# Four layers over eight batches: share row over the whole stack, products moved, keys before queries

## The chip, the cores and the metric
The kernel runs on one core of a Trainium2 chip. The metric is the device time of one execution in microseconds (us). All times below are us unless marked ns. The engines are PE (TensorE, matmul), DVE (VectorE), ACT (ScalarE), POOL (GpSimd) and SP (SyncE), which issues every DMA.

## The reference, cut to what matters
Four residual layers run on `x` of (8, 512, 512), for each of 8 batches:

```
x = x + einsum(T[fwd_steps - 1], x)                        # L0
x = x + x @ weight[subject].T + bias[subject]              # L1
q = ((side + b_self) @ Wq + bq)                            # L2, 16 heads of 32
k = ([x + b_prev, side + b_self] @ Wk + bk), v = ([x, side] @ Wv + bv)
score_prev = q @ k[:512].T * SCALE (masked by length)
score_self = (q * k[512:]).sum(-1) * SCALE                 # one own key per query
w = softmax([score_prev, score_self])
x = x + (w[:-1] @ v[:512] + w[-1] * v[512:]) @ Wo + bo
x = x + x @ W3[cat] + b3                                   # L3
```

Each query therefore attends to 512 keys and to one key of its own, whose weight multiplies its own value. That weight is what the diff calls the share of the own key.

## The kernel before, in words
Matrices are split into a high and a low part of the type fp32r, and a 128x128x512 product is three matmuls (high by high, high by low, low by high: lines 407, 408, 409). The text calls such a triple a product; a unit is four of them, for one bank of 512 columns (`gb0` or `gb1`, in turn).

There is one body for each batch (`body(i, last)` on each engine); bodies 1 to 6 are a hardware loop, bodies 0 and 7 are written out. A body does L1, the first projections and the values; then the attention in `G` = 4 groups of four heads; then the tail, which is the output projection (`l2_out`, ordered by `out_order`), and L3 (`l3_order`). The products of L0 for the next batch run inside the fourth group.

A group g on PE is written out by hand:
- eight `max_tile` (L566, two matmuls each, into `sc0` and `sc1` in turn). DVE reduces each to maxima (L1106). A product of a projection stands between two tiles (the tuple `between`), some more behind the last (`tail`). Ahead of the fourth tile stands `begin_sums(g - 1)` (L648), which starts the denominators of the group before in the bank `ms` with the own key's share.
- `sums(g - 1)` (L640) adds the probabilities of the group before, which POOL has added up in three steps (L957, `all_ready`); `self_scores` (L592); two products (`ahead`); `transpose_rows` (L602); two products (`behind`).
- eight `prob_tile` (L582): the scores again, transposed; ACT takes their exponentials into `probs` (L790). Tile t waits for exponential t - 2, since two `sc` banks take turns. Four products stand in between (`within`), as do `weigh(g, 0..3)` (L622), which multiply probabilities by values, and `spread_self` (L611), which spreads the own key's weight over the heads.

`max_tile(g, 0)` waits for two stacks, `qst[.., g % 2]` and `kst[.., g % 2]`, which SP fills by SBUF to SBUF copies of 256 KB each: `q_hi` twice, `q_lo` once, `k_hi` twice, `k_lo` once, and for g < 2 also the mask row and four rows named picks. SP's queue is in order. The stacks have 109 rows in use: 96 for the three stacked parts, a mask row, four rows for the maxima, and eight for the weights of the own key in a high and a low part. The stationary matrix `selw_r` is zero in rows 0 to 100 and picks the eight last ones.

The projections of group g + 1 are made in group g: the key unit, then the query unit, then the own value, then the own key. `k_lo` is made by DVE (`split_k`, L1096) from the bank of the key unit; the own-value unit writes that bank next, so its first product, which is the first of `ahead`, waits for `k_split`. In the fourth group the units are those of L0 for the next batch: there `sum_x1(i + 1, m)` (L1059) takes the bank of unit m, and `x1_low` (L1063) on DVE with `x1_next_block` (L810) on ACT split the sum. The second block of `l2_out` waits for `sum_x1(i + 1, 3)`.

Of the kernel before, what the change touches and what calls it, by code (L numbers as in the profile page):

```python
# [35 lines left out]
C = D // P  # L36
DH = 32
G = 4
# [23 lines left out]
def build(nc, x_blk, xT, Tt, w1_blk, b1, seqT, wq, wk, wv, wo, bq, bk, bv, bo, b_prev, b_self,  # L62
          w3_blk, b3, steps, subjects, lengths, cats, consts, sels, selw, iota, out):
    with ExitStack() as ctx:
# [168 lines left out]
        def _(sp):  # L233
# [51 lines left out]
            def fill(i, g):  # L285
                s, group = g % 2, G * i + g
                ready, split, freed = group + 1, group + 1, TILES * (group - 1) if g else C * (i + 1)
                if not isinstance(i, int):
                    ready, split, freed = sp.lower_val(ready), sp.lower_val(split), sp.lower_val(freed)
                wait(sp, sp_ready if g else x2_sum, freed)  # L290
                stack(qst, s, q_hi, (0, 2), qhi_ready, ready, qst_in[s])
                stack(qst, s, q_lo, (1,), q_split, split, qst_in[s])
                if g < 2:
                    fill_row(qst, ROW_MASK, s, masks[B:B + 1, :], qst_in[s])
                    sp.dma_start(kst[ROW_LESS:K_ALL, s].bitcast(F32),
                                 picks.rearrange("a (h n) -> a h n", h=HG)).then_inc(kst_in[s], 16)
                    fill_row(kst, ROW_MASK, s, masks[bass.ds(i, 1), :], kst_in[s])

            def fill_k(i, g):
                ready = split = G * i + g + 1  # L300
# [4 lines left out]

            def body(i, last):
                fill(i, 0)
                fill_k(i, 0)
                if at_start(i):
                    for n in range(C):  # L310
                        load(wo[n], raw_shared(3, n), w_lo, C + n + 1)
                fill(i, 1)
                fill_k(i, 1)
                if at_start(i):
                    for part in range(2):
                        sp.wait_ge(w_lo, 3 * C)
                        sp.dma_start(wo_parts[part], at_s[:, part].bitcast(F32)).then_inc(wo_kept, 16)
                if not last:
                    used, value = (w_lo, 2 * C) if at_start(i) else (w3_lo, C * (i - 1))
                    for m in range(2):  # L320
                        load_xb(i + 1, m, used, value + m + 1)
                    for kc in range(2, C):
                        load_t(i + 1, kc, used, value + kc + 1)
                fill(i, 2)
                fill_k(i, 2)
                if not last:
                    for kc in range(2):
                        load_t(i + 1, kc, xb_lo, C * (i + 1) + kc + 1)
                fill(i, 3)
                fill_k(i, 3)  # L330
                if at_start(i):
                    sp.wait_ge(wo_kept, 32)
                if not last:
                    for m in range(2):
                        load_xt(i + 1, m, t_lo, C * (i + 1) + m + 1)
                    for m in range(2, C):
                        load_xb(i + 1, m, t_lo, C * (i + 1) + m + 1)
                sp.wait_ge(gemm_ready, units(i) + U_L0)
                for part in range(2):
                    sp.dma_start(wo_s[:, part].bitcast(F32), wo_parts[part]).then_inc(wo_in, 16)  # L340
                if not last:
                    for m in range(2, C):
                        load_xt(i + 1, m, xb_lo, C * (i + 1) + m + 1)
                c = index(2, i, 0, 31)
                wait(sp, out_ready, C * i)
                sp.dma_start(bcol[:, B3], flat(b3[bass.ds(c, 1)])).then_inc(b3_in, 16)
                for m in range(C):
                    if m == C - 1 and not last:
                        load_w1(i + 1)
                        load_seq(i + 1, range(C))  # L350
                    used, value = (w3_lo, C * (i - 1) + m + 1) if last else (x1_lo, C * (i + 1) + m + 1)
                    load(flat(w3_blk[bass.ds(c, 1), m]), raw_w3(i, m, last), used, value)
                for m in range(1, C):
                    sp.wait_ge(out_ready, C * i + m + 1)
                    for block_m in ((1, 0) if m == 1 else (m,)):
                        sp.dma_start(flat(out[bass.ds(i, 1), block_m]), xres[:, block_m]).then_inc(out_kept[block_m], 16)
# [47 lines left out]
        def _(pe):  # L404
# [115 lines left out]

            def out_order(step):

                for m, kc in ([(m, kc) for m in range(2, C) for kc in range(C - 1)] + [(m, C - 1) for m in range(C)]):
                    step(m, kc)

            def l3_order(step):
# [5 lines left out]
            def body(i, last):  # L532
# [112 lines left out]
                def begin_sums(g):  # L645

                    pe.wait_ge(u_ready, G * i + g + 1)
                    pe.matmul(ms[:, :], selw_r[ROW_MASK:K_SELF, :], qst[ROW_MASK:K_SELF, g % 2, 0, :], start=True,  # L648
                              stop=False, tile_position=(ROW_MASK, 0))

                def sums(g):

# [9 lines left out]

                usual = ((1, 1, 1, 1, 1, 1, 0), 2, 2, 2, (1, 1, 1, 1))
                closing = ((0, 0, 0, 0, 0, 0, 0), 0, 0, 0, (1, 1, 1, 1))
                shares = (usual, usual, usual, closing if last else usual)
                beside_next(C)
                for g in range(G):
# [17 lines left out]
                    prob_tile(g, 2)  # L687
                    beside_next(within[1])
                    prob_tile(g, 3)
                    prob_tile(g, 4)  # L690
                    beside_next(within[2])
                    prob_tile(g, 5)
                    weigh(g, 0)
                    weigh(g, 1)
# [27 lines left out]
        def _(act):  # L722
# [89 lines left out]
            def body(i, last):  # L812
# [61 lines left out]
                for g in range(G):  # L874
# [5 lines left out]
                        project_q_hi(i, g + 1)  # L880
                    elif not last:
                        x_hi_block(i + 1, 2)
                        x1_next_block(i + 1, 0)
                    if g:
                        reciprocal(i, g - 1)
                    self_weight(i, g)
# [12 lines left out]
                    for t in range(TILES):  # L899
                        prob_tile(i, g, t)  # L900
                        if g == G - 1 and not last and t == 5:
                            x1_next_block(i + 1, 1)
                            x1_next_block(i + 1, 2)
                reciprocal(i, G - 1)
                attended(i, G - 1)
                if not last:
# [113 lines left out]
        def _(dve):  # L1020
# [148 lines left out]
            def body(i, last):  # L1169
# [23 lines left out]
                for g in range(G):  # L1193
                    for t in range(TILES):
                        max_tile(i, g, t)
                        if t == 5 and g < G - 1:
                            split_k(i, g + 1)
                        if t == 4 and g == G - 1 and not last:
                            sum_x1(i + 1, 0)
                    negative_max(i, g)  # L1200
                    self_argument(i, g)
                    split_self(i, g)
# [12 lines left out]
                            t_block(i + 1, kc)  # L1215
                    if g == G - 1 and not last:
                        sum_x1(i + 1, 2)
                        x1_low(i + 1, 0)
                        x1_low(i + 1, 1)
                    weigh_self(i, g)  # L1220
                    if g == G - 1 and not last:
                        x1_low(i + 1, 2)
                    if g < G - 1:
                        self_product(i, g + 1)
                    add_self(i, g)
                if not last:
                    sum_x1(i + 1, 3)
                normalise(i, G - 1)
                attended_lo(i, G - 1)
                if not last:  # L1230
# [92 lines left out]
```

## Time and profile before

| what | us |
|---|---|
| median of 3 runs (lowest, highest) | 1377.05 (1376.1, 1378.09) |
| the profiled execution | 1375.96 |
| its span, first to last instruction | 1374.1 |
| PE busy in the span | 1329.6 (97%) |
| DVE, ACT, POOL busy | 750.1, 588.9, 566.4 |
| mean granted PE clock | 0.995 of full |
| a body, from first tile to first tile (body 3) | 167.46 |
| its four groups | 26.71, 27.05, 27.08, 27.56 |

PE's busy time counts a matmul from its start to its modelled end, and matmuls overlap, so what a matmul costs is read from the distance between starts: about 0.23 for 512 columns in a stream.

### The profile page before, as it was taken

What the parts mean: (1) busy time and instruction counts of PE and PEld (TensorE: products, weight loads), DVE (VectorE), ACT (ScalarE), POOL (GpSimd) and SP (SyncE); (2) the same over time, 40 slices, a digit from 0 to 9 for tenths busy, and PEclk for the clock granted to TensorE, in tenths of its full rate; (3) what the DMA queues carried; (4) which work ended last, traced back from release to release, by engine and by line L of the source; (5) the groups of instructions that cost most, each with busy time, mean ns of one, the idle gap of its engine ahead of it and who ended that gap; (6) DMA issues with size and microseconds to landing.
All of it is one profiled execution on the core that took longest, in us unless ns stands there. A gap on an engine that the chain in (4) does not pass through costs nothing.

```text
span 1374.1 us, 18418 instructions
## 1 busy us (share of the span) xinstructions
PE 1329.6 (97%) x6368; PEld 907.1 (66%) x6368; DVE 750.1 (55%) x1019; ACT 588.9 (43%) x855; POOL 566.4 (41%) x240
## 2 busy tenths in 40 slices
PE   6999999999999999999999999999999999999988
PEld 5666568665786557856587565875668666686645
DVE  4376654566445665446553475535754467535653
ACT  4345532454325534254443434434453344523443
POOL 4145550456405554056340663316623265323442
PEclk9999999999999999999999999999999999999989
DMA  6565533564336632466235652355534546343350
GB/s 205 126 140 77 146 116 48 87 90 125 115 47 103 90 122 99 62 104 126 71 108 68 108 137 77 87 68 92 137 107 73 82 62 145 99 78 48 54 130 31
DMA packets 68888, 133.65 MB, mean 97 GB/s; under 512 B 10911, under 2 KB 11039, under 8 KB 66480
## 3 DMA queue, kind: packets, MB, share of 16 engines
q1 hardware_dynamic: 68856, 133.24, 46.7%
q8 instruction: 19, 0.31, 0.1%
q14 instruction: 13, 0.11, 0.0%
HBM read 72.34 MB, written 10.54 MB: 60 GB/s over the span
## 4 chain that ended last, share of the span: by engine, by line
PE 78%; DVE 7%; issue 5%; DMA 4%; POOL 2%; ACT 2%; SPq 2%; DVEq 0%; ACTq 0%; POOLq 0%
PE gb L407 16%; PE gb L408 15%; PE gb L409 15%; PE sc L566 8%; PE sc L582 7%; PE pv L622 5%; DVE mx L1106 4%; DMA kst<-k_lo 4%; PE ms L640 3%; PE pv L592 2%; PE sc L407 1%; PE sc L408 1%; PE sc L409 1%; ACT probs L790 1%; POOL probs L957 1%
## 5 line engine op out<-in xcount | busy, mean ns | idle before, releaser
L957 POOL TENSOR_TENSOR probs<-probs 128x2048 f32<-128x2048 f32 x80 | 366.3, 4592 | 216.8 <-ACT probs L790 214.9
L1106 DVE TENSOR_REDUCE mx<-sc 128x2 f32<-128x1024 f32 x256 | 301.9, 1222 | 127.9 <-PE sc L566 127.9
L790 ACT ACTIVATE probs<-sc 128x1024 f32<-128x1024 f32 x256 | 246.4, 1023 | 53.4 <-PE sc L582 48.6
L954 POOL TENSOR_TENSOR q_lo<-q_f,q_hi 128x512 fp32r<-128x512 f32 x24 | 31.0, 1292 | 402.6 <-ACT q_f L744 402.6
L566 PE MATMUL sc<-kst,qst 97*128 97x512 f32 x512 | 170.2, 414 | 20.0 <-DVE mx L1106 10.7
L582 PE MATMUL sc<-qst,kst 101*128 101x512 f32 x512 | 163.0, 423 | 2.2 <-DVE qst L1140 1.2
L566 PEld LDWEIGHTS sc<-kst,qst 97*128 97x128 f32 x512 | 90.3, 189 | 77.8 <-issue 35.5
L582 PEld LDWEIGHTS sc<-qst,kst 101*128 101x128 f32 x512 | 84.8, 189 | 78.1 <-ACT probs L790 55.1
L622 PE MATMUL pv<-probs,v_sb 128*32 128x512 f32 x1024 | 123.1, 598 | 0.0
L1147 DVE TENSOR_TENSOR vself<-ms,vself 128x512 f32<-128x512 f32 x32 | 22.0, 689 | 172.1 <-PE ms L611 172.1
L752 ACT ACTIVATE k_hi<-gb,bcol 128x512 fp32r<-128x512 f32 x32 | 22.1, 689 | 166.5 <-PE gb L409 162.0
L941 POOL TENSOR_TENSOR qst<-raw,kst 128x512 fp32r<-128x512 f32 x32 | 41.7, 1322 | 123.2 <-ACT kst L732 123.2
L775 ACT ACTIVATE ms<-ms 128x512 f32<-128x512 f32 x32 | 18.6, 582 | 115.2 <-PE ms L640 115.2
L622 PEld LDWEIGHTS pv<-probs,v_sb 128*32 128x32 f32 x1024 | 26.6, 108 | 61.9 <-ACT probs L790 38.4
L739 ACT ACTIVATE q_hi<-gb,bcol 128x512 fp32r<-128x512 f32 x32 | 22.0, 687 | 105.9 <-PE gb L409 102.5
L1078 DVE SCALAR_TENSOR_TENSOR xres<-gb,bcol,xres 128x512 f32<-128x512 f32 x48 | 35.4, 750 | 54.0 <-PE gb L409 54.0
L1063 DVE TENSOR_TENSOR qst<-raw,kst 128x512 fp32r<-128x512 f32 x28 | 46.3, 1654 | 31.9 <-ACT kst L810 31.9
L407 PE MATMUL gb<-x_s,wblk 128*128 128x512 f32 x128 | 53.5, 418 | 8.1 <-DVE x_s L1023 8.1
L828 ACT ACTIVATE x_s<-sc 128x512 fp32r<-128x512 f32 x32 | 19.2, 599 | 95.7 <-DVE sc L1070 95.7
L407 PE MATMUL gb<-ts_s,wv_s 128*128 128x512 f32 x128 | 53.6, 419 | 0.0
L407 PE MATMUL gb<-ts_s,wq_s 128*128 128x512 f32 x128 | 50.6, 396 | 3.0 <-POOL ts_s L967 3.0
L763 ACT ACTIVATE v_sb<-gb 128x512 f32<-128x512 f32 x32 | 19.1, 598 | 79.4 <-PE gb L409 79.4
(156 smaller groups left out, 2807.4 us busy)
## 6 DMA issues: line engine op xcount, KB each, us to landing
qst<-q_hi SPq DMA_DIRECT2D x64, 256.0 KB
kst<-k_hi SPq DMA_DIRECT2D x64, 256.0 KB
ts_s<-wo_parts SPq DMA_DIRECT2D x16, 1024.0 KB, 7.0
raw<-in_w_blk SPq DMA_DIRECT2D x36, 256.0 KB, 2.7
raw<-in_Tt SPq DMA_DIRECT2D x32, 256.0 KB, 7.1
qst<-q_lo SPq DMA_DIRECT2D x32, 256.0 KB
kst<-k_lo SPq DMA_DIRECT2D x32, 256.0 KB
out_t<-xres SPq DMA_DIRECT2D x32, 256.0 KB, 2.0
```

The lines of the kernel that those rows point to most:

```text
L407: pe.matmul(dst, lhs(0), rhs(0), start=start, stop=False)
L408: pe.matmul(dst, lhs(0), rhs(1), start=False, stop=False)
L409: return pe.matmul(dst, lhs(1), rhs(0), start=False, stop=stop)
L566: mm = pe.matmul(sc[t % 2][:, j], qst[0:K_MAX, slot, h0 + j, cols(c)], kst[0:K_MAX, slot, h0 + j, :], start=True, stop=True)
L582: mm = pe.matmul(sc[t % 2][:, j], kst[0:K_ALL, slot, h0 + j, cols(c)], qst[0:K_ALL, slot, h0 + j, :], start=True, stop=True)
L622: mm = pe.matmul(pv[row:row + DH, :], v_sb[:, c, P * g + row:P * g + row + DH], probs[:, c, h], start=(c == 0), stop=(c == C - 1), tile_po ...
L640: mm = pe.matmul(ms[row:row + DH, :], ones, probs[:, c, h], start=False, stop=last_part, tile_position=(0, row))
L790: act.activation(probs[:, t // 2, 2 * (t % 2):2 * (t % 2) + 2], sc[t % 2][:, :, :], ACT.Exp).then_inc(probs_ready, 1)
L941: pool.tensor_tensor(dst, raw[:, slot], hi_part.bitcast(F32), ALU.subtract).then_inc(ready, 1)
L957: pool.tensor_tensor(probs[:, c], probs[:, c], probs[:, other], ALU.add).then_inc(ready, 1)
L1063: dve.tensor_tensor(x1l[:, m], raw[:, m], x1h[:, m].bitcast(F32), ALU.subtract).then_inc(x1_lo, 1)
L1106: dve.tensor_reduce(mx[:, c, h0:h0 + 2], sc[t % 2][:, :, :], AX.X, ALU.max).then_inc(red_ready, 1)
```

## The change
Five things are changed; the number of products and of their matmuls is the same.
1. `begin_sums` multiplies rows 0 to 108 of the stack in one 109-row matmul, where it used a 13-row tile at row 96.
2. One product goes from `tail` to the place between the seventh and the eighth maximum tile, and one goes from between the fifth and sixth probability tile to ahead of the fifth.
3. SP sends the mask rows first, then (for g > 0) the keys, then the queries.
4. On DVE `split_k` and `sum_x1(i + 1, 0)` go behind the eighth reduction; `sum_x1(i + 1, 3)` goes ahead of `add_self`; three `x1_low` go behind it. On ACT `x1_next_block(i + 1, 0)` joins the other two behind the sixth exponential.
5. `out_order` takes the last step of output block 0 one product earlier.

```diff
@@ fill (SP)
                 wait(sp, sp_ready if g else x2_sum, freed)
-                stack(qst, s, q_hi, (0, 2), qhi_ready, ready, qst_in[s])
-                stack(qst, s, q_lo, (1,), q_split, split, qst_in[s])
                 if g < 2:
                     fill_row(qst, ROW_MASK, s, masks[B:B + 1, :], qst_in[s])
                     sp.dma_start(kst[ROW_LESS:K_ALL, s].bitcast(F32),
                                  picks.rearrange("a (h n) -> a h n", h=HG)).then_inc(kst_in[s], 16)
                     fill_row(kst, ROW_MASK, s, masks[bass.ds(i, 1), :], kst_in[s])
+                if g:
+                    fill_k(i, g)
+                stack(qst, s, q_hi, (0, 2), qhi_ready, ready, qst_in[s])
+                stack(qst, s, q_lo, (1,), q_split, split, qst_in[s])
@@ body (SP): the calls behind fill(i, 1), fill(i, 2), fill(i, 3)
-                fill_k(i, 1)
-                fill_k(i, 2)
-                fill_k(i, 3)
@@ out_order
-                for m, kc in ([(m, kc) for m in range(2, C) for kc in range(C - 1)] + [(m, C - 1) for m in range(C)]):
+                for m, kc in ((2, 0), (2, 1), (2, 2), (3, 0), (3, 1), (0, 3), (3, 2), (1, 3), (2, 3), (3, 3)):
@@ begin_sums
-                    pe.matmul(ms[:, :], selw_r[ROW_MASK:K_SELF, :], qst[ROW_MASK:K_SELF, g % 2, 0, :], start=True,
-                              stop=False, tile_position=(ROW_MASK, 0))
+                    pe.matmul(ms[:, :], selw_r[0:K_SELF, :], qst[0:K_SELF, g % 2, 0, :], start=True, stop=False)
@@ body (PE)
-                usual = ((1, 1, 1, 1, 1, 1, 0), 2, 2, 2, (1, 1, 1, 1))
+                usual = ((1, 1, 1, 1, 1, 1, 1), 1, 2, 2, (1, 1, 1, 1))
                     prob_tile(g, 3)
+                    beside_next(within[2])
                     prob_tile(g, 4)
-                    beside_next(within[2])
                     prob_tile(g, 5)
@@ body (ACT), fourth group
                         x_hi_block(i + 1, 2)
-                        x1_next_block(i + 1, 0)
...
                         if g == G - 1 and not last and t == 5:
-                            x1_next_block(i + 1, 1)
-                            x1_next_block(i + 1, 2)
+                            for m in range(3):
+                                x1_next_block(i + 1, m)
@@ body (DVE)
                         max_tile(i, g, t)
-                        if t == 5 and g < G - 1:
-                            split_k(i, g + 1)
-                        if t == 4 and g == G - 1 and not last:
-                            sum_x1(i + 1, 0)
+                    if g < G - 1:
+                        split_k(i, g + 1)
+                    elif not last:
+                        sum_x1(i + 1, 0)
                     negative_max(i, g)
...
                     if g == G - 1 and not last:
                         sum_x1(i + 1, 2)
-                        x1_low(i + 1, 0)
-                        x1_low(i + 1, 1)
                     weigh_self(i, g)
-                    if g == G - 1 and not last:
-                        x1_low(i + 1, 2)
                     if g < G - 1:
                         self_product(i, g + 1)
+                    elif not last:
+                        sum_x1(i + 1, 3)
                     add_self(i, g)
                 if not last:
-                    sum_x1(i + 1, 3)
+                    for m in range(3):
+                        x1_low(i + 1, m)
```

## Rows read from the trace of the kernel before

**Rows 1.** The page: busy times, and the chain that ended last, by engine.
```profile
PE 1329.6 (97%) x6368; PEld 907.1 (66%) x6368; DVE 750.1 (55%) x1019; ACT 588.9 (43%) x855; POOL 566.4 (41%) x240
PE 78%; DVE 7%; issue 5%; DMA 4%; POOL 2%; ACT 2%; SPq 2%; DVEq 0%; ACTq 0%; POOLq 0%
```
**Rows 2.** Groups by shape: line, tiles, count, busy, mean ns, idle before, releasers.
```profile
L566 PE MATMUL sc<-kst,qst 97*128 97x512 f32 x512 | 170.2, 414 | 20.0 <-DVE mx L1106 10.7 <-DMA kst<-k_lo 8.3 <-issue 0.9
```
**Rows 3.** Timeline of PE, body 3, second group: start, length, operation, idle before.
```profile
595.74 0.73 PE L566 MATMUL sc<-kst,qst 97*128 97x512 f32 x2 [1.42 <-DMA kst<-k_lo]
...
599.11 0.40 PE L409 MATMUL gb<-x_s,wk_s 128*128 128x512 f32 x1
599.44 0.50 PE L648 MATMUL ms<-qst,sel_r 13*128 13x512 f32 x1
599.86 0.73 PE L566 MATMUL sc<-kst,qst 97*128 97x512 f32 x2
600.43 0.40 PE L407 MATMUL gb<-x_s,wk_s 128*128 128x512 f32 x1
...
604.25 0.73 PE L566 MATMUL sc<-kst,qst 97*128 97x512 f32 x2 [0.15 <-DVE mx L1106]
...
606.29 1.06 PE L640 MATMUL ms<-probs,cst 128*32 128x512 f32 x8
...
608.20 0.48 PE L407 MATMUL gb<-ts_s,wv_s 128*128 128x512 f32 x1
...
617.00 1.92 PE L622 MATMUL pv<-probs,v_sb 128*32 128x512 f32 x16
...
619.89 0.40 PE L611 MATMUL ms<-qst,sel_r 109*128 109x512 f32 x1
620.13 0.40 PE L407 MATMUL gb<-ts_s,wk_s 128*128 128x512 f32 x1
```
**Rows 4.** Timeline of DVE and of ACT in the same group.
```profile
604.11 0.74 DVE L1096 SCALAR_TENSOR_TENSOR k_lo<-gb,bcol,k_hi 128x512 fp32r<-128x512 f32 x1
604.77 2.35 DVE L1106 TENSOR_REDUCE mx<-sc 128x2 f32<-128x1024 f32 x2
608.48 0.17 DVE L1114 SCALAR_TENSOR_TENSOR rows<-mx,pv 128x16 fp32r<-128x16 f32 x1 [1.36 <-PE pv L592]
...
612.23 5.91 ACT L790 ACTIVATE probs<-sc 128x1024 f32<-128x1024 f32 x6
```
**Rows 5.** Timeline of body 3, first group: DVE, then PE.
```profile
569.70 7.06 DVE L1106 TENSOR_REDUCE mx<-sc 128x2 f32<-128x1024 f32 x6 [13.32 <-PE sc L566]
...
579.58 0.49 PE L407 MATMUL gb<-ts_s,wv_s 128*128 128x512 f32 x1
```
**Rows 6.** Timeline of SP's queue, body 3, first group: the last key copy.
```profile
586.47 0.61 SPq L278 DMA_DIRECT2D kst<-k_lo  x1
```
**Rows 7.** Timeline of body 2, fourth group: PE, then ACT.
```profile
491.48 0.73 PE L566 MATMUL sc<-kst,qst 97*128 97x512 f32 x2 [0.71 <-DVE mx L1106]
...
493.52 1.06 PE L640 MATMUL ms<-probs,cst 128*32 128x512 f32 x8
...
505.36 1.15 ACT L810 ACTIVATE kst<-raw 128x512 fp32r<-128x512 f32 x2
```
**Rows 8.** Timeline of body 2, tail: PE, then DVE.
```profile
513.07 0.50 PE L407 MATMUL gb<-at_s,ts_s 128*128 128x512 f32 x1 [0.32 <-DVE raw L1059]
...
518.07 0.50 PE L407 MATMUL sc<-at_s,ts_s 128*128 128x512 f32 x1
...
520.89 0.75 DVE L1166 SCALAR_TENSOR_TENSOR at_s<-ms,bcol,at_s 128x512 fp32r<-128x512 f32 x1 [0.76 <-ACT at_s L802]
```
**Rows 9.** Timeline: POOL's three additions ahead of fourth group (body 2), third (body 3).
```profile
477.88 13.80 POOL L957 TENSOR_TENSOR probs<-probs 128x2048 f32<-128x2048 f32 x3 [7.21 <-ACT probs L790]
...
627.48 4.60 POOL L957 TENSOR_TENSOR probs<-probs 128x2048 f32<-128x2048 f32 x1
...
633.34 1.06 PE L640 MATMUL ms<-probs,cst 128*32 128x512 f32 x8
```

## The prediction

> **What bounds the kernel now.** I read the page first: PE is busy for 97% of the span and carries 78% of the chain that ended last, while DVE, POOL and ACT are idle for about half of it [rows 1]. So a piece of PE time that is removed is gained, unless another engine was about to bind in the same place. PE's plain stream can't be shortened by this change, since it has the same matmuls; what it can take away are holes. The group row of the maximum tiles shows 20.0 us of idle time ahead of them: 10.7 waiting for a reduction on DVE, 8.3 for the copy of `k_lo`, 0.9 without a releaser [rows 2]. The rest of the holes are not idle time by the profile, because a matmul's modelled end covers them; they show in the timeline only as starts further apart than 0.24, the distance from L611 to its successor [rows 3]. So I read the timelines of a steady body, engine by engine. The starts repeat from body to body, so I work out one and multiply.
>
> **The own key's share.** From the last matmul of a product at 599.11 to the first of the next product at 600.43 PE starts four matmuls: that one, L648 and two of L566. They take 1.32 [rows 3]; as a plain stream they would take 4 x 0.235 = 0.94. The 13-row tile costs 0.38 more than a matmul, ahead of it, behind it, and in a slow first matmul of the tile that follows. The 109-row form is not new: L611 has the same operands and starts 0.24 ahead of its successor [rows 3]. So each `begin_sums` that stands in a PE stream saves 0.38. There are 32. One, in body 7's fourth group, stands among tiles without products between them, which go at DVE's pace; I give it nothing. 31 x 0.38 = 11.8. Above it could be no more than 32 x 0.38 = 12.2; below, it is worth nothing where DVE sets the pace (third rival).
>
> The Trainium skill, TensorEngine Tiling (Array Packing), sections Theoretical Speedup and When to Use Tiling, speaks against this edit: for a contraction of at most 32 rows it advises row tiling, with up to four times the throughput. If the 13-row tile really took a quarter of a plain matmul's 0.24, 31 of them would become 31 x 0.18 = 5.6 dearer. The rows show the reverse, with one such tile alone among full ones, and the same page's Key Properties has a reason that agrees: a change of tiling mode drains the engine.
>
> **The product between the last two maximum tiles.** A tile and a product are five matmuls, 1.17; a reduction takes 1.22 on its own, and six in a row take 7.06, so they follow each other every 1.17 as well [rows 5]. DVE keeps up exactly. Before the change the eighth tile, with no product ahead, comes too early and waits for DVE [rows 3]. With the change, second and third group: the fourth tile starts at 599.86 - 0.28 = 599.58 and the eighth four periods of 1.17 later, at 604.26, where it stood before (604.25), but with one product more ahead of it. The reduction it needs (the sixth) is over by 604.2, where `k_lo` follows it [rows 4], and before that if the fourth tile is early; no wait. Behind it are its two matmuls, one product and 0.07 for the change to L640: 0.47 + 0.70 + 0.07, so L640 starts at 605.50 instead of 606.29. That is 0.79, of which 0.38 are counted, so 0.41 more. 16 groups: 6.6.
>
> In the fourth group the wait of the eighth tile is 0.71 instead of 0.15 [rows 3, 7], because `sum_x1(i + 1, 0)` sits between reductions. It goes too: 0.41 + 0.56 = 0.97. Bodies 0 to 6: 7 x 0.97 = 6.8.
>
> What does `split_k` hold up at its new place? Behind it on DVE are the maxima's negation and all that leads to `transpose_rows`; behind its semaphore is the first product of `ahead`. In the second group the eighth reduction starts about 604.92, `k_lo` 606.09, and it ends at 606.83. The first own-value product would start at 608.20 - 0.79 = 607.41, and the negation at 608.48 - 0.79 = 607.69, ahead of which DVE was idle for 1.36 [rows 3, 4]. Both clear it, by 0.5 and more. In the first group there is no L640 to cover: the eighth reduction starts at 569.70 + 7 x 1.17 = 577.89, `k_lo` at 579.06 and ends at 579.80, so the product that started at 579.58 [rows 5] starts at about 579.86, 0.28 later than before, although the tile phase itself is 0.4 shorter. Some of it is hidden, since the probability tiles there wait for copies of rows too: between 0 and 0.28, I take 0.15, the middle. 8 x 0.15 = 1.2 lost.
>
> **Keys before queries.** The last of SP's copies for the second group is `k_lo`, issued at 586.47 [rows 6]; PE waits for it until 595.74, 1.42 past the end of its work [rows 3]. With 1.5 MB in flight the copies are limited by their rate, and the landing comes 9 after the issue. After the change the masks and `k_hi` go out while the reductions still run, `k_lo` at about 579.9, and the last copy is `q_lo`, which is issued just after POOL has made it, about four earlier than 586.47. Even if it too takes 9, it lands near 591.6, ahead of 594.3, when PE is ready. The loads from HBM that stand behind it in the queue are issued earlier and move up with it. So the wait goes: 8.3 + 0.9 = 9.2 [rows 2]. If only the order changed and not the end of the landing, nothing of it goes: the bound on the other side. In the other groups PE does not wait for a copy, so nothing is gained there. For the first group the three mask copies now stand ahead of `q_hi`; SP waits for the query there, so they fill a gap.
>
> **The tail.** The second block of `l2_out` waits 0.32 for `sum_x1(i + 1, 3)`, and its first matmul is slower by 0.1 after the stall (0.50 against 0.40) [rows 3, 8]. The sum now stands ahead of `add_self`, so it no longer waits for the last `weigh`, nor for the `x1_low` in between. 7 x 0.4 = 2.8. The three `x1_low` come into DVE's idle time ahead of `normalise`; they delay the first load of W3, which L3 needs only after the whole output projection.
>
> **Edits that cost.** Six exponentials take 5.91, 0.98 each [rows 4]: ACT sets the pace of the probability tiles. With a product ahead of it the fifth tile no longer waits, but it is later by 0.6, so that its exponential starts 0.25 later, and the sixth tile waits for the fourth exponential (612.23 + 3 x 0.98 + 1.02 = 616.2) where it had a product before. `weigh(g, 0)` then starts at 616.3 + 0.58 + 0.08, which is 617.0 as before [rows 3]. I give this 0 in all groups; the bounds are a gain of 0.2 in 31 groups (6) and a loss of 0.1 (3). In the fourth group ACT has three `x1_next_block` of 0.55 instead of two [rows 7] behind a sixth exponential that is 0.25 later, ahead of the last two. The eighth is then 0.35 later and `weigh(3, 3)`, which had 0.2 to spare, starts 0.2 later: 7 x 0.2 = 1.4 lost.
>
> `out_order`: the last denominators are ready as PE starts at 518.07, and the low part of the attended block is made from 520.89 to 521.64 [rows 8]. Before, six products (4.2) covered that; five cover 3.55, until 521.62. PE then waits some 0.05 and has a slow first matmul. What starts earlier, the first sum on DVE, leads to nothing, since DVE takes the second sum before the low part that L3 waits for, and that one's product keeps its place. 8 x 0.15 = 1.2 lost; bounds 0 and 0.4 each.
>
> **The sum.** -11.8 - 6.6 - 6.8 + 1.2 - 9.2 - 2.8 + 1.4 + 1.2 = -33.4. The profiled execution took 1375.96, so 1342.6; the median of the runs shown is 1.1 above it, so 1343.7. Rounded down to 1343, since the slow first matmuls behind the waits of the first group are not counted.
>
> **The rivals.**
> - POOL becomes late. Its three additions run 13.80 from the first `weigh` and end at 491.68, 1.84 ahead of L640 at 493.52 [rows 7, 9]; in the third group the last addition ends at 632.08, 1.26 ahead [rows 9]. The change brings L640 closer by 0.38 + 0.97 and by 0.79, which leaves 0.5 in both. In the second group 2.8 were left, 2.3 are used up. If POOL starts 1 us later or I overrate this slack, each such group gives 0.5 back: 23 x 0.5 = 11.5, so about 1355. 1 in 10.
> - The copies still end last: the same 1.5 MB, now with `q_lo` last. 9.2 stay: 1352. Against it, a third of the bytes leaves before the reductions end. 1 in 10.
> - DVE sets the pace of the maximum tiles, so the cheap matmul is filled by a wait there, and the change does not do what it says. Its 1.22 for one reduction speaks for it, the 7.06 for six against it. Left are the 8 `begin_sums` in the tails (3.0), the copies and the tail's wait: 1377 - 3 - 9.2 - 2.8 + 3.8 = 1366. 4 in 100.
> - The small tile is the cheap one, as that rule has it: 1343 + 11.8 + 5.6 = 1360. 2 in 100.
> - More comes out: the probability tiles gain their 0.2, `out_order` costs nothing: down to 1335. 8 in 100.
> - Slower than before: `split_k` and `sum_x1(i + 1, 0)`, behind the eighth reduction, hold the first product of `ahead` in every group. If they ended d later than I place them, the first groups would lose 8d and the 23 others d - 0.55 each. It outweighs 33.4 from d = 1.5. An operation of 0.74 would have to be blocked for twice its length. POOL's additions, the only thing of such a length, are over 1 us before. 2 in 100.
>
> The forecast itself has 6 in 10, with its own range 1338 to 1348 (the terms' bounds). The rest, some 4 in 100, are small mixtures of these. From 1336 to 1353 lies all of the forecast's case, most of the copies' and a part of the first and fifth rival: 8 in 10. A difference of 0.2% (2.8 us) is about what a measurement of this kernel can tell from none. Only the last rival and a sum of several could end within it or above: faster 0.96, same 0.02, slower 0.02.
>
> **What the profile of the changed kernel would show.** L648's successor of the same form 0.24 behind it, with no 13-row shape left. No idle time of L566 behind `k_lo`, and at most a few tenths in total behind DVE. In the second group, L640 9.75 behind the first maximum tile instead of 10.55; in the fourth 9.75 instead of 11.1. In the first group, a wait of some 0.6 of the first own-value product for `k_lo` on DVE. Wrong would be: an idle time of L640 behind POOL, of L566 behind `q_lo`, or of the product behind L592 in later groups.

## The result, and the profile after

The changed kernel takes 1343.78 us (median of 4 runs, 1342.95 to 1344.49) against 1376.57 for the kernel before in the same session (4 runs, 1375.7 to 1378.09). The ratio is 0.976, interval 0.9744 to 0.9777: 2.4% faster. The prediction was 1343, with a range of 1338 to 1348.

The page of the changed kernel, parts 1 and 4, and the row of the groups by shape that answers to [rows 2]. Its line numbers differ from those of before, mostly by being one to three lower.
```profile
span 1341.5 us, 18403 instructions
PE 1313.8 (98%) x6368; PEld 914.5 (68%) x6368; DVE 725.1 (54%) x1019; ACT 591.1 (44%) x855; POOL 567.2 (42%) x240
PE 93%; DVE 3%; POOL 2%; issue 1%; ACT 1%; DMA 0%; SPq 0%; DVEq 0%
L565 PE MATMUL sc<-kst,qst 97*128 97x512 f32 x512 | 164.7, 403 | 2.4 <-DVE mx L1103 2.4
```
PE had 78% of the chain that ended last [rows 1] and has 93%; DMA had 4% and has none. The idle time ahead of the maximum tiles is 2.4 instead of 20.0 [rows 2]: nothing is left behind `k_lo`. What is left behind DVE is all in body 7's fourth group, whose tiles have no products between them; 2.5 of the 10.7 stood there before too.

The five stretches of body 3, from its first maximum tile to that of body 4: four groups and the tail. Columns: length, busy time of PE, weight loads, DVE, ACT, POOL, granted clock, DMA share, GB/s.
```profile
557.50:582.79 25.29, 24.80 (x127) 16.75 (x125) 13.54 (x18) 11.79 (x15) 5.80 (x2) 1.00 0.60 104
582.79:609.04 26.25, 26.25 (x139) 17.03 (x135) 15.74 (x21) 14.07 (x19) 17.63 (x7) 1.00 0.52 80
609.04:635.37 26.33, 26.28 (x138) 17.02 (x135) 19.95 (x29) 13.04 (x17) 15.09 (x5) 1.00 0.60 107
635.37:661.84 26.47, 26.45 (x139) 16.85 (x135) 16.90 (x23) 13.28 (x18) 16.41 (x6) 1.00 0.23 92
661.84:720.24 58.40, 58.27 (x270) 45.79 (x266) 23.35 (x34) 20.09 (x35) 15.22 (x12) 1.00 0.43 100
sum 162.74, PE 162.04 PEld 113.44 DVE 89.48 ACT 72.28 POOL 70.16; mean PE 32.41 PEld 22.69 DVE 17.90 ACT 14.46 POOL 14.03
```
The same stretches were 26.71, 27.05, 27.08, 27.56 and 59.06 before. So they fell by 1.42, 0.80, 0.75, 1.09 and 0.66; the forecast's terms give 1.27 (the wait of 1.42 less 0.15), 0.79, 0.79, 1.15 and 0.63. A body fell from 167.46 to 162.74, by 4.72 where the terms give 4.63.

PE in body 3, second group, the counterpart of [rows 3]:
```profile
586.37 0.40 PE L647 MATMUL ms<-qst,sel_r 109*128 109x512 f32 x1
586.61 0.64 PE L565 MATMUL sc<-kst,qst 97*128 97x512 f32 x2
587.79 0.63 PE L565 MATMUL sc<-kst,qst 97*128 97x512 f32 x2
...
591.29 0.63 PE L565 MATMUL sc<-kst,qst 97*128 97x512 f32 x2
592.55 1.06 PE L639 MATMUL ms<-probs,cst 128*32 128x512 f32 x8
```
The share's matmul takes 0.24 of the stream, and the eighth tile comes without a wait. L639 starts 9.76 behind the first tile (582.79), where L640 stood 10.55 behind it. This is read from starts alone; the busy column shows little of it (26.25 of 26.25, against 26.90 of 27.05).

DVE in the same group and in the first group of body 3, then PE's first own-value product in that first group, as in [rows 4, 5]:
```profile
593.10 0.74 DVE L1093 SCALAR_TENSOR_TENSOR k_lo<-gb,bcol,k_hi 128x512 fp32r<-128x512 f32 x1
594.74 0.17 DVE L1111 SCALAR_TENSOR_TENSOR rows<-mx,pv 128x16 fp32r<-128x16 f32 x1 [0.90 <-PE pv L591]
...
567.48 0.74 DVE L1093 SCALAR_TENSOR_TENSOR k_lo<-gb,bcol,k_hi 128x512 fp32r<-128x512 f32 x1
...
568.28 0.50 PE L406 MATMUL gb<-ts_s,wv_s 128*128 128x512 f32 x1 [0.49 <-DVE k_lo L1093]
```
In the second group DVE still has 0.90 of idle time behind `k_lo`. In the first group PE waits 0.49 for it and starts that product 10.78 behind the first tile, as forecast (10.83; 10.55 before).

### The profile page after: what moved, and what is told of

It is laid out like the page before. It is cut to its first block, busy times and chain, and to the rows that moved or that the text cites. A ratio compares the mean times of both kernels' runs of the same rounds, so it can differ in the third digit from the quotient of the medians.

```text
span 1341.5 us, 18403 instructions
## 1 busy us (share of the span) xinstructions
PE 1313.8 (98%) x6368; PEld 914.5 (68%) x6368; DVE 725.1 (54%) x1019; ACT 591.1 (44%) x855; POOL 567.2 (42%) x240
## 4 chain that ended last, share of the span: by engine, by line
PE 93%; DVE 3%; POOL 2%; issue 1%; ACT 1%; DMA 0%; SPq 0%; DVEq 0%
PE gb L406 19%; PE gb L407 18%; PE gb L408 18%; PE sc L581 11%; PE pv L621 9%; PE sc L565 9%; PE ms L639 3%; PE pv L591 2%; DVE mx L1103 1%; PE sc L406 1%; PE sc L407 1%; PE sc L408 1%; POOL probs L954 1%; PE pv L601 1%; PE ms L647 1%
## 5 line engine op out<-in xcount | busy, mean ns | idle before, releaser
L565 PE MATMUL sc<-kst,qst 97*128 97x512 f32 x512 | 164.7, 403 | 2.4 <-DVE mx L1103 2.4
L565 PEld LDWEIGHTS sc<-kst,qst 97*128 97x128 f32 x512 | 94.5, 189 | 45.9 <-issue 20.1
L406 PE MATMUL gb<-x_s,wblk 128*128 128x512 f32 x128 | 53.1, 415 | 8.5 <-DVE x_s L1020 8.0
L406 PE MATMUL gb<-ts_s,wv_s 128*128 128x512 f32 x128 | 53.6, 418 | 3.9 <-DVE k_lo L1093 3.9
L406 PE MATMUL gb<-ts_s,wq_s 128*128 128x512 f32 x128 | 51.1, 400 | 2.7 <-POOL ts_s L964 2.7
L406 PE MATMUL gb<-x_s,kst 128*128 128x512 f32 x128 | 50.5, 395 | 1.0
```

The costliest lines, as they stand in the source:

```text
L406: pe.matmul(dst, lhs(0), rhs(0), start=start, stop=False)
L565: mm = pe.matmul(sc[t % 2][:, j], qst[0:K_MAX, slot, h0 + j, cols(c)], kst[0:K_MAX, slot, h0 + j, :], start=True, stop=True)
```

## The experiments

Each kernel differs from the changed kernel or from the kernel before by one of the edits, except the last, which takes three back. All were timed beside the kernel before, whose medians were 1376.3 to 1376.6 in every session. "Theory" and "rival" are the two readings that the text ahead of each result sets against each other. Where two medians are close, the length of a body in the two traces tells more: from one body to the next, bodies 2 to 6 of a kernel repeat to 0.2 or better.

**The small tile back.**
```diff
-                    pe.matmul(ms[:, :], selw_r[0:K_SELF, :], qst[0:K_SELF, g % 2, 0, :], start=True, stop=False)
+                    pe.matmul(ms[:, :], selw_r[ROW_MASK:K_SELF, :], qst[ROW_MASK:K_SELF, g % 2, 0, :], start=True,
+                              stop=False, tile_position=(ROW_MASK, 0))
```


> The changed kernel with the 13-row tile back in begin_sums. Theory (PE's stream binds, the tile costs 0.38 in it 31 times): 11.8 us slower than the changed kernel, near 1355.6. Rival one (DVE sets the pace of the maximum tiles and would fill the room with a wait): only the tails show it, 8 x 0.38 = 3.0, near 1346.8. Rival two (a 13-row tile is cheap, a 109-row matmul dear): up to 5.6 faster, near 1338.

1354.98 (1354.44 to 1355.36), ratio to before 0.9842 (0.9826 to 0.9859): 11.2 slower than the changed kernel. PE of this kernel around L647, body 3:
```profile
589.94 0.40 PE L408 MATMUL gb<-x_s,wk_s 128*128 128x512 f32 x1
590.27 0.50 PE L647 MATMUL ms<-qst,sel_r 13*128 13x512 f32 x1
590.69 0.73 PE L565 MATMUL sc<-kst,qst 97*128 97x512 f32 x2
591.26 0.40 PE L406 MATMUL gb<-x_s,wk_s 128*128 128x512 f32 x1
```
From L408 to L406 it is 1.32 again, and body 3 is 1.46 longer than in the changed kernel for its four uses. The theory holds and both rivals fall. In this kernel a 13-row tile alone in a stream of full ones costs 0.37 to 0.38 more than the 109-row matmul. Whether that comes from the change of tiling mode, as the prediction took it, or from something else in the small tile, no run here separates.

**The large matmul alone, on the kernel before.** The same edit the other way round.

> The kernel before with nothing changed but the 109-row matmul in begin_sums. Theory (each of 31 tiles costs 0.38 in a stream that PE sets): 11.8 faster than the kernel before, near 1364.7, with the distance from the third to the fourth maximum tile down from 1.69 to 1.41 and that to the fifth from 1.27 to 1.17. Rival (beside the old reductions, with k_lo among them, DVE sets the pace and eats it): the wait of the eighth tile grows by as much, and 3 remain, near 1373.5.

1367.72 (1366.76 to 1368.11), ratio 0.9934 (0.9919 to 0.9949): 8.9 faster, 2.9 less than expected. In the groups it is there: around the share's matmul the distances of the tiles fall from 1.68 and 1.27 to 1.41 and 1.17. It is missing in the tail, body 3:
```profile
674.65 0.40 PE L409 MATMUL gb<-at_s,ts_s 128*128 128x512 f32 x1
674.88 0.40 PE L648 MATMUL ms<-qst,sel_r 109*128 109x512 f32 x1
675.78 0.50 PE L407 MATMUL gb<-at_s,ts_s 128*128 128x512 f32 x1 [0.50 <-DVE raw L1058]
```
L407 waits 0.50 for `sum_x1(i + 1, 3)`, where it waited 0.32 [rows 8], and it starts 1.13 behind L409, where it started 1.14 behind it. PE got there earlier, the sum did not. The 0.38 of seven tails (2.7) had been booked to this edit, and belongs to it only together with the move of the sum.

**The tail's DVE order back.**
```diff
                         sum_x1(i + 1, 2)
+                        x1_low(i + 1, 0)
+                        x1_low(i + 1, 1)
                     weigh_self(i, g)
+                    if g == G - 1 and not last:
+                        x1_low(i + 1, 2)
                     if g < G - 1:
                         self_product(i, g + 1)
-                    elif not last:
-                        sum_x1(i + 1, 3)
                     add_self(i, g)
                 if not last:
-                    for m in range(3):
-                        x1_low(i + 1, m)
+                    sum_x1(i + 1, 3)
```


> The changed kernel with DVE's old order in the fourth group's end (x1_low 0 and 1 ahead of weigh_self, x1_low 2 behind it, sum_x1(i + 1, 3) behind add_self); ACT's order stays new. Theory (x1_low waits for POOL's addition, so sum_x1(3) ends at a time that POOL sets, and a cheaper begin_sums ahead of the block that waits only lengthens the wait, as e5's tail shows): the wait in the tail is 0.6 to 0.8 in seven bodies, 4.2 to 5.6 slower than the changed kernel, near 1348.5. Rival (the two are additive, as the prediction summed them): 0.4 x 7 = 2.8 slower, near 1346.5.

1352.13 (1351.6 to 1354.01), ratio 0.9827 (0.981 to 0.9843): 8.4 slower than the changed kernel, more than either expectation. DVE, POOL and PE of this kernel, body 2:
```profile
497.50 4.96 DVE L1060 TENSOR_TENSOR qst<-raw,kst 128x512 fp32r<-128x512 f32 x2 [5.38 <-ACT kst L808]
...
504.19 0.68 DVE L1056 TENSOR_TENSOR raw<-gb,raw 128x512 f32<-128x512 f32 x1
...
496.71 4.60 POOL L954 TENSOR_TENSOR probs<-probs 128x2048 f32<-128x2048 f32 x1 [7.19 <-PE pv L621]
...
504.92 0.50 PE L406 MATMUL gb<-at_s,ts_s 128*128 128x512 f32 x1 [0.95 <-DVE raw L1056]
```
Two `x1_low` (0.68 each elsewhere) take 4.96: the first alone lasts 4.36, until just behind the end of POOL's addition at 501.31. The Trainium skill, SBUF — State Buffer, section SBUF: two separate sides, says that a VectorE operation with two SBUF inputs and a GpSimd operation take turns at a port that they share, each holding it to its end; the trace agrees. The kernel before had this hold too, in the same place of body 2:
```profile
506.02 4.59 DVE L1063 TENSOR_TENSOR qst<-raw,kst 128x512 fp32r<-128x512 f32 x1 [4.57 <-ACT kst L810]
505.47 4.59 POOL L957 TENSOR_TENSOR probs<-probs 128x2048 f32<-128x2048 f32 x1 [7.22 <-ACT probs L790]
```
The sum, which reads a PSUM bank, is not held in the changed kernel, though POOL adds from 494.43 to 499.03:
```profile
497.20 0.69 DVE L1056 TENSOR_TENSOR raw<-gb,raw 128x512 f32<-128x512 f32 x1
```
So with DVE's old order all that follows on DVE, `sum_x1(i + 1, 3)` last, ends at a time that POOL sets. In the kernel before the sum started 2.27 behind the end of POOL's addition; here it is 2.88, since one `x1_low` more stands in between: ACT's new order makes both blocks ready only behind POOL's start, where `x1_low(0)` ran ahead of it before. The expectation missed that. PE waits 0.95, 6.5 in seven tails. So ACT's move is safe only with DVE's; DVE's without ACT's was not run. The prediction's 0.4 a body is right for the kernel before; taking DVE's order back in the changed kernel costs three times that.

**The product back behind the last tile.**
```diff
-                usual = ((1, 1, 1, 1, 1, 1, 1), 1, 2, 2, (1, 1, 1, 1))
+                usual = ((1, 1, 1, 1, 1, 1, 0), 2, 2, 2, (1, 1, 1, 1))
```


> The changed kernel with no product between the seventh and eighth maximum tiles and two behind the eighth, as before; the DVE order stays new. Theory: the eighth tile comes early, waits 0.2 for the sixth reduction, and L640 starts 0.38 later in 23 groups; in the first groups the own-value product waits for k_lo anyway, so 0: 8.7 slower than the changed kernel, near 1352.5. Rival (the gain there came from taking k_lo and sum_x1 out from between the reductions, the product's place is worth nothing): within 1 us of the changed kernel.

1351.64 (1351.01 to 1352.19), ratio 0.9817 (0.9801 to 0.9833): 7.9 slower. The waits of PE in this kernel (waiting line, releaser, total, times, longest):
```profile
PE sc L565 <- DVE mx L1103: 6.1, 34, 0.9
```
Before the change it was 10.7 for this pair [rows 2], with the sums between the reductions; here they are behind them and the wait is back in most groups. The second and third group of body 3 are 26.63 and 26.75 long, against 26.25 and 26.33, and the fourth with the tail is 0.38 longer too. The forecast for the product's place was 0.41 in each of 23 groups, 9.4 in all (6.6, and 2.9 of the 6.8 of the fourth groups); the groups give 0.4, and the medians, which also hold the scatter of the start, give 7.9.

**`split_k` and `sum_x1(i + 1, 0)` back between the reductions.**
```diff
                         max_tile(i, g, t)
-                    if g < G - 1:
-                        split_k(i, g + 1)
-                    elif not last:
-                        sum_x1(i + 1, 0)
+                        if t == 5 and g < G - 1:
+                            split_k(i, g + 1)
+                        if t == 4 and g == G - 1 and not last:
+                            sum_x1(i + 1, 0)
```


> The changed kernel with split_k back behind the sixth reduction and sum_x1(i + 1, 0) behind the fifth; the product stays between the last two tiles. Theory: second and third groups unchanged, first groups up to 0.15 shorter (no wait for k_lo), fourth groups 0.15 to 0.3 longer: between 1 us faster and 2 us slower than the changed kernel. Rival (this move is where the gain of the tile phase comes from): 0.4 in 23 groups back, 9 slower.

1344.96 (1342.39 to 1346.36), ratio 0.9772 (0.9756 to 0.9789): no difference from the changed kernel that these runs resolve. Its profile has two that cancel. First and fourth group of body 3:
```profile
557.22:582.25 25.03, 24.89 (x126) 16.61 (x124) 13.77 (x18) 11.76 (x15) 5.80 (x2) 1.00 0.64 105
634.86:661.59 26.73, 26.69 (x139) 16.77 (x135) 16.77 (x23) 13.26 (x18) 16.35 (x6) 1.00 0.25 92
```
The first group is 0.26 shorter than in the changed kernel, the fourth 0.26 longer. The rival falls: in the second and third group (26.26 and 26.35) the move is worth nothing once the product stands there. In the first group it costs (in body 0 alone it gains, 25.59 against 25.72).

**SP's old order, and the new one alone.**
```diff
                 wait(sp, sp_ready if g else x2_sum, freed)
+                stack(qst, s, q_hi, (0, 2), qhi_ready, ready, qst_in[s])
+                stack(qst, s, q_lo, (1,), q_split, split, qst_in[s])
                 if g < 2:
...
-                if g:
-                    fill_k(i, g)
-                stack(qst, s, q_hi, (0, 2), qhi_ready, ready, qst_in[s])
-                stack(qst, s, q_lo, (1,), q_split, split, qst_in[s])
```
with `fill_k(i, g)` again behind each `fill(i, g)`.

> The changed kernel with SP's old order (queries, masks, keys). Theory: in the first group k_lo is issued some 4 us later and PE waits for it before the second group's first maximum tile, 1.35 to 1.5 in bodies 1 to 6 and about 1 in body 7: 8.5 to 9.5 slower than the changed kernel, near 1352.8. Rival (the wait went because the products and reductions moved, not because of the order): within 1 us of the changed kernel.

1349.17 (1348.79 to 1350.6), ratio 0.9802 (0.9786 to 0.9818): 5.4 slower, less than the theory's 8.5. PE and SP's queue, body 3:
```profile
585.50 0.72 PE L566 MATMUL sc<-kst,qst 97*128 97x512 f32 x2 [0.97 <-DMA kst<-k_lo]
...
569.58 1.19 SPq L278 DMA_DIRECT2D qst<-q_hi  x2
...
573.12 0.67 SPq L282 DMA_DIRECT2D qst<-masks  x1
573.83 0.46 SPq L295 DMA_DIRECT2D kst<-picks  x1
574.40 0.69 SPq L282 DMA_DIRECT2D kst<-masks  x1
575.13 1.27 SPq L278 DMA_DIRECT2D kst<-k_hi  x2
576.46 0.61 SPq L278 DMA_DIRECT2D kst<-k_lo  x1
```
The landing is again 9 behind the issue of `k_lo`, but the wait is 0.97 instead of 1.42. So about a third of each wait goes with something else. It can be read here: `q_hi` is issued 10.38 behind the first maximum tile of the group (559.20), where it was 10.79 in the kernel before, because the query unit ends 0.4 earlier with the product in its new place. The other way round, on the kernel before:

> The kernel before with nothing changed but SP's new order (masks, keys, queries). Theory (the wait for the last copy stands behind the three mask copies; it goes with any order that sends them early): all of the 9.2 goes, near 1367.3, and the first group of a steady body falls from 26.7 to 25.2. Rival (part of the wait went because the new kernel's first group sends its queries 0.4 earlier, which e2 shows as 5.5 left instead of 9.2): 5.5 faster, near 1371, with 0.4 of wait left in each body.

1366.64 (1365.67 to 1368.78), ratio 0.9932 (0.9916 to 0.9949): 9.7 faster, with no wait for a copy. The first group of body 3 in this kernel:
```profile
566.11:591.32 25.21, 25.02 (x127) 16.52 (x125) 13.72 (x18) 11.68 (x15) 5.81 (x2) 1.00 0.64 104
```
So the order takes the whole wait on its own. It is worth 9.7 on the kernel before and 5.4 in the changed one, where the other edits have taken 0.4 of each wait already.

**Which part of the order.** Masks first, but queries ahead of keys:
```diff
-                if g:
-                    fill_k(i, g)
                 stack(qst, s, q_hi, (0, 2), qhi_ready, ready, qst_in[s])
                 stack(qst, s, q_lo, (1,), q_split, split, qst_in[s])
+                if g:
+                    fill_k(i, g)
```


> The changed kernel with the mask rows first, but then the queries and the keys last. Theory one (what counts is that the three mask copies, 1.9 us of SP's queue, leave from between the stacks): k_lo is issued 1.9 earlier than in the old order, which is more than the 1.03 that PE waited there, so as fast as the changed kernel, within 1 us. Theory two (the keys have to leave while the reductions still run, since the 1.5 MB in flight set the landing): the landing hardly moves, and some 0.8 of the wait is left in six bodies, 4 to 5.5 slower than the changed kernel.

1341.99 (1341.78 to 1343.21), ratio 0.9751 (0.9736 to 0.9766): as fast as the changed kernel. SP and PE, body 3:
```profile
571.66 0.61 SPq L278 DMA_DIRECT2D kst<-k_lo  x1
...
581.73 0.73 PE L565 MATMUL sc<-kst,qst 97*128 97x512 f32 x2
```
The median is 1.8 lower, more than the 1 that was expected at most, but the intervals overlap and body 3 is 162.66 long against 162.74. `k_lo` is issued 10.1 ahead of PE's need of it, and nothing waits. Theory one holds: once the three mask copies are out of the way, sending keys ahead of queries is worth nothing here. The same order on the kernel before, where the wait was 1.42, was not run.

**The share's matmul twice.**
```diff
-                    pe.matmul(ms[:, :], selw_r[0:K_SELF, :], qst[0:K_SELF, g % 2, 0, :], start=True, stop=False)
+                    pe.matmul(ms[:, :], selw_r[0:K_SELF, :], qst[0:K_SELF, g % 2, 0, :], start=True, stop=True)
+                    pe.matmul(ms[:, :], selw_r[0:K_SELF, :], qst[0:K_SELF, g % 2, 0, :], start=True, stop=False)
```


> The changed kernel with the 109-row matmul of begin_sums issued twice (the second overwrites the first, so the result is the same). Theory (PE sets the pace there): 31 x 0.235 = 7.3 slower than the changed kernel, near 1351.1. Rival (DVE does, and the room is free): only the 8 in the tails show, 1.9 slower, near 1345.7.

1348.15 (1347.45 to 1350.98), ratio 0.9799 (0.9784 to 0.9814): 4.4 slower, between the two. PE, body 3:
```profile
588.29 0.40 PE L647 MATMUL ms<-qst,sel_r 109*128 109x512 f32 x1
588.53 0.40 PE L648 MATMUL ms<-qst,sel_r 109*128 109x512 f32 x1
588.77 0.62 PE L565 MATMUL sc<-kst,qst 97*128 97x512 f32 x2
589.92 0.62 PE L565 MATMUL sc<-kst,qst 97*128 97x512 f32 x2
```
The second matmul takes its full 0.24, and no wait appears, so DVE's pace is not what absorbs it. But the tiles behind it come every 1.15, not every 1.17 as in the changed kernel, and over the distances up to L639 that gives 0.08 to 0.09 back, so that a group is only 0.15 longer. Why they do is open.

**The changed kernel with three edits taken back.** `split_k` of the first group behind the sixth reduction, the fifth probability tile ahead of its product, `out_order` as before:
```diff
                         max_tile(i, g, t)
-                    if g < G - 1:
+                        if g == 0 and t == 5:
+                            split_k(i, 1)
+                    if 0 < g < G - 1:
                         split_k(i, g + 1)
-                    elif not last:
+                    if g == G - 1 and not last:
                         sum_x1(i + 1, 0)
...
-                    beside_next(within[2])
                     prob_tile(g, 4)
+                    beside_next(within[2])
...
-                for m, kc in ((2, 0), (2, 1), (2, 2), (3, 0), (3, 1), (0, 3), (3, 2), (1, 3), (2, 3), (3, 3)):
+                for m, kc in ([(m, kc) for m in range(2, C) for kc in range(C - 1)] + [(m, C - 1) for m in range(C)]):
```


> The changed kernel with three edits that e4 and its profile speak against: split_k of the first group back behind the sixth reduction (0.24 x 8 = 1.9), the fifth probability tile ahead of the product again (0.17 in seven fourth groups, 1.2), and out_order as before (0.08 x 8 = 0.6). Theory: 3.7 faster than the changed kernel, near 1340.1, with the fourth group at 26.3 and the tail at 58.85. Rival (the terms overlap with waits behind them): less than 1 us.

1339.87 (5 runs, 1338.68 to 1342.27), ratio 0.9737 (0.9723 to 0.975): the fastest of all, 3.9 below the changed kernel; 3.7 was expected. First and fourth group of body 3:
```profile
555.48:580.55 25.07, 24.94 (x126) 16.55 (x125) 13.78 (x18) 11.68 (x15) 5.81 (x2) 1.00 0.64 105
633.17:659.50 26.33, 26.30 (x139) 16.86 (x135) 16.88 (x23) 13.19 (x18) 16.34 (x6) 1.00 0.24 93
```
They are 0.22 and 0.14 shorter than in the changed kernel, and the tail is 0.14 shorter (58.26). The intervals of the two kernels just overlap. From the first maximum tile of body 0 to that of body 7 the two traces differ by 2.8, so about 3 of the 3.9 are the edits; the rest is within the scatter between executions that the last section shows.

## Why the prediction was right, point by point

- **The stream of PE binds.** Shown: a matmul more in each group makes the group longer, and each edit that was undone alone cost time, except the move of `split_k` and `sum_x1(i + 1, 0)`. The sizes are another matter: the share and the product came back with about theirs (11.2 for 11.8, 7.9 for 9.4), the copies with less (5.4 for 9.2), the tail's order with more (8.4 for 2.8).
- **The total, 1343 against 1343.8.** The bodies bear the sum out (4.63 forecast, 4.72 measured). That the totals agree to 0.8 is a little luck too: the bodies gained 0.1 each beyond the forecast, and the profiled execution lost 0.9 ahead of its first tile, as the last section shows.
- **The own key's share, 11.8.** Undone in the changed kernel it gives 11.2. Alone on the kernel before it gives 8.9, since in the tails the next wait takes it. The step "each `begin_sums` that stands in a PE stream saves 0.38" holds for the groups; in the tail it needed the tail's own term to be true.
- **The product, 6.6 + 6.8.** Measured 7.9 for its place, where 9.4 of this was booked; the stretches of second, third and fourth group fell by 0.80, 0.75 and 1.09 against 0.79, 0.79 and 1.15. Why it works is as it was put: 1.17 for tile and product, and DVE keeps up. In the fourth group of body 3 the product's place and the move of `sum_x1(i + 1, 0)` gave 0.86 together (1.09, less 0.37 for the share, plus the 0.14 lost below), where 0.97 was forecast; taken back one at a time they cost 0.38 and 0.26. The sign "at most a few tenths in total behind DVE" was wrong (2.4), since it left out body 7's fourth group, which the change leaves as it was.
- **`split_k` in the first group, 0.15 lost.** The product started 0.23 later. Of that 0.08 was left at the end of the group (25.29 against the 25.21 of the kernel before with only its copies mended). The bound of 0.28 was right, the middle too high. The move was not needed there: with `split_k` left between the reductions and the product in its new place, the group is 25.03.
- **The copies, 9.2.** All of the wait is gone, and the order alone is enough for it (9.7). But the step "keys before queries" named a part that is not needed: the prediction let `k_hi` and `k_lo` leave early, and in the changed kernel it is enough that the three mask copies do. It also counted the term as if it were independent, which it is not (5.4 when undone).
- **The tail's wait, 2.8.** It is gone; the tail fell by 0.66 against 0.63. The share in it that each edit has can't be told apart, as they wait for each other. The prediction put the wait down to the last `weigh` and to the `x1_low` in between; it did not see that one of these was held for 4.59 by POOL's addition in the kernel before.
- **The probability tiles, 0.** In the changed kernel the sixth tile starts 0.57 behind the fifth and the first `weigh` where it stood; nothing gained. In the fourth group the last `weigh` starts 1.02 behind the third instead of 0.88, 0.14 plus 0.03 lost, against 0.2.
- **`out_order`, 0.15.** As forecast PE stalls at the moved product: its first matmul took 0.50 (510.06 against 509.28 + 0.68). Ahead of L3 0.11 a body is left (its first matmul starts 14.78 behind that of the tail, against 14.67 with the old order in the last experiment).
- **The rival of POOL** did not come to pass, with the slack that was left as worked out:
```profile
468.13 13.85 POOL L954 TENSOR_TENSOR probs<-probs 128x2048 f32<-128x2048 f32 x3 [7.20 <-PE pv L621]
...
482.42 1.06 PE L639 MATMUL ms<-probs,cst 128*32 128x512 f32 x8
```
In body 2, fourth group, POOL ends at 481.98, 0.44 ahead of L639 (1.84 before; 0.5 was forecast). This is the next thing to bind: of another 0.5 off PE between the first `weigh` and L639, only about 0.44 could be gained there.
- **The rival of a slower kernel** was given 2 in 100 because an operation of 0.74 would have to be blocked for twice its length. Blocks of six times the length do occur here, but in `x1_low`, which has two inputs in SBUF; `k_lo` (0.74 to 0.75) and the sums (0.67 to 0.69), which read a PSUM bank, were not held once in the kernel before, in the changed one and in that with DVE's old order.

## What to carry to other kernels

Where an engine is busy for 97% of the span, look for holes in the distances between the starts of its instructions, not in its busy time, and price a small tile in a stream of full ones by those distances. Edits that remove neighbouring waits don't add up: undo each in the new kernel and make each alone in the old one, since a gain can need a second edit to show (the tail), or be claimed by two (the copies). When a change that helps is a bundle, take its parts back one by one: three of them cost about 3 here.

## What was not expected of the hardware

The granted clock has short stretches at the lower level, 1.2 GHz, whose place differs between executions. From 40 to 60 us, first in the profiled execution of the kernel before, then in that of the changed one; then the fourth group of body 7 in the changed kernel and in that with the doubled matmul:
```profile
40.00:60.00 20.00, 17.20 (x77) 11.95 (x78) 7.91 (x16) 7.73 (x15) 4.67 (x3) 1.00 0.57 107
```
```profile
40.00:60.00 20.00, 17.46 (x73) 12.07 (x74) 7.93 (x16) 7.76 (x15) 4.69 (x3) 0.91 0.58 106
1285.88:1315.01 29.13, 24.02 (x102) 12.84 (x99) 14.05 (x19) 10.54 (x13) 13.63 (x3) 0.77 0.26 104
```
```profile
1290.50:1318.99 28.49, 22.86 (x104) 12.33 (x100) 13.95 (x19) 10.53 (x13) 13.65 (x3) 0.82 0.27 106
```
Both places come with waits of PE: it was busy for 11.54 of the first 20 us and for 3.46 of the five from 41 to 46, and the tiles of body 7 that have no products between them waited 2.4. In the changed kernel the first maximum tile starts 0.9 later (69.28 against 68.38). The low stretch as such does not explain this: eight of the twelve profiled executions have 0.91 from 40 to 60 us. What goes with it is where the stretch lies. In four of the eight (the changed kernel, the doubled matmul, SP's old order, the tail's DVE order) it reaches past 46 us (0.96 to 0.99 from 46 to 60), and the first maximum tile starts at 69.2 to 69.4; in the other four that stretch is at 1.00 and the tile starts at 68.3 to 68.6, as it does where nothing is low (68.2 to 68.7). The second makes the fourth group of body 7 0.64 longer in the one than in the other, although that other has a matmul more. So a difference of a microsecond between two executions can be this and not the edit; the steady bodies are the better measure.

The other is that of the doubled matmul: four tiles come every 1.15 behind it and every 1.17 without it, at the same granted clock, and no run here shows why.
